# Gram products of a DLRM tower, one per sample in 32 columns of the array, with other constants and loads at the start

### What does this kernel compute?

```python
x = layer_norm(dense_t @ Wd.T, gd, bd)                      # 128 numbers per sample
y = layer_norm(einsum('bnd,ed->bne', sparse_t, Ws), gs, bs) # 26 x 128
y = layer_norm(einsum('bne,pn->bep', y, Wsi), gsi, bsi)     # 128 x 32
T = concatenate([x[:, None, :], swapaxes(y, 1, 2)], axis=1) # 33 x 128
Z = einsum('bnd,bmd->bnm', T, T)                            # 33 x 33 per sample
Zflat = Z[:, TRIL_I, TRIL_J]                                # 528 pairs below the diagonal
z = (layer_norm(Zflat @ Wl.T, gl, bl) * mask)               # 384 of 512 in use
h = relu(concatenate([z, r_dense_t], axis=1) @ W_top1 + b_top1)
h = relu(h @ W_top2 + b_top2)
y = h @ W_top3
```

### What does the change do?

- Gram product: 16 matmuls of a 128 x 32 stationary and a 128 x 34 moving operand for 16 samples, in place of four of 128 x 128 and 128 x 136. Sample j of four writes partitions 32j to 32j+31. Each sample's 32 rows in `tvec` are followed by its x and a row of ones. Each half `g` writes its own PSUM bank, and waits for the copy of two halves before in place of one.
- Copy: one of 128 x 136 in place of two of 128 x 512 and 128 x 32.
- DRAM: one write of 128 rows of 4,352 bytes for four steps in place of eight writes; 18 reads a part in place of 17.
- Start: `mix` is built by VectorE from a loaded `wrow`, in place of 13 matmuls with a loaded `spread`; the loads are issued from SP and ACT; the row numbers of the first block are loaded and offset first, by VectorE in place of GpSimd; a first Sqrt on ScalarE is issued early.
- End: the last four steps are written by SP alone in place of SP and ACT.

```diff
-TW = 4 * PJ + 8
+QW = PJ + 2
+TW = 4 * QW
-ND = PJ // 2
+ND = PJ // 2 + 1
...
 def write_pairs
-            r, i = slice(PJ * j, PJ * j + PJ), n % 2
-            at = pairs[4 * n + j]
-            engine.dma_start(at[0:PJ * PJ * TI].rearrange("(p f) -> p f", p=PJ),
-                             gram_now[r, i, j].rearrange("p q t -> p (q t)")).then_inc(s_gw[i], 16)
-            engine.dma_start(at[PJ * PJ * TI:].rearrange("(e q t) -> q e t", e=2, q=PJ),
-                             extra_now[r, i, 2 * j:2 * j + 2, :]).then_inc(s_gw[i], 16)
+            at = pairs[n * P * QW * TI:(n + 1) * P * QW * TI]
+            engine.dma_start(at.rearrange("(p f) -> p f", p=P),
+                             gram_now[:, n % 2].rearrange("p q t -> p (q t)")).then_inc(s_gw[n % 2], 16)
...
 SP, start
-            sp.dma_start(ids[:], a["ids"]).then_inc(s_ids, 16)
             sp.dma_start(base[:], a["c_base"]).then_inc(s_ids, 16)
-            sp.dma_start(ident, a["c_ident"]).then_inc(s_const, 16)
-            sp.dma_start(big, a["c_big"]).then_inc(s_const, 16)
-            sp.dma_start(wsd, a["Wsd"]).then_inc(s_const, 16)
             sp.dma_start(small[:], a["small"]).then_inc(s_const, 16)
             sp.dma_start(vecs[:], a["vecs"]).then_inc(s_const, 16)
-            sp.dma_start(spread, a["c_spread"]).then_inc(s_const, 16)
             sp.dma_start(bsr, a["bs"].to_broadcast([P, E])).then_inc(s_const, 16)
+            sp.dma_start(ids[:, 1:], a["ids"][:, 1:]).then_inc(s_more, 16)
...
 ACT, start
+            act.dma_start(ids[:, 0:1], a["ids"][:, 0:1]).then_inc(s_ids, 16)
+            act.dma_start(scaled[:].rearrange("p i g d -> p (i g d)")[:, 0:TILES * PJ], a["wrow"]).then_inc(s_mixw, 16)
+            act.dma_start(big, a["c_big"]).then_inc(s_mixw, 16)
+            act.dma_start(ident, a["c_ident"]).then_inc(s_const, 16)
+            act.dma_start(wsd, a["Wsd"]).then_inc(s_const, 16)
+            act.wait_ge(s_chain, 2)
+            nc.scalar.activation(std_x[:, 0:1], eps[:, 0:1], ACT.Sqrt)
...
 GpSimd, start
-            pool.wait_ge(s_ids, 32)
-            nc.gpsimd.tensor_tensor(ids[:]..., base[:]..., ALU.add).then_inc(s_idx, 1)
             pool.wait_ge(s_idx, 1)
...
 TensorE
-            for i in range(TILES):
-                mm = pe.matmul(ps_y[0][:, i * PJ:(i + 1) * PJ], spread[:, i, :], wsit[:], start=True, stop=True)
-            mm.then_inc(pp, 1)
...
 gram_y
-                if k + g:
-                    pe.wait_ge(a_z, 2 * k + g)
+                if k:
+                    pe.wait_ge(a_z, 2 * k + g - 1)
                 for t in range(4):
-                    tv = tvec[:, k % 2, g, t, :]
-                    mm = pe.matmul(ps_z[:, t // 2, (t % 2) * TW:(t % 2 + 1) * TW], tv[:, 0:4 * PJ], tv,
-                                   start=True, stop=True)
+                    for j in range(4):
+                        tv = tvec[:, k % 2, g, t, QW * j:QW * j + QW]
+                        mm = pe.matmul(ps_z[PJ * j:PJ * j + PJ, g, t * QW:(t + 1) * QW], tv[:, 0:PJ], tv,
+                                       start=True, stop=True)
                 mm.then_inc(s_z, 1)
...
 copy_gram
-                src = ps_z[:, :, 0:2 * TW].rearrange("p b (t q) -> p b t q", t=2)
-                nc.scalar.activation(
-                    gram_now[:, n % 2, :, :, at].rearrange("p j q (b t) -> p b t j q", b=2),
-                    src[:, :, :, 0:4 * PJ].rearrange("p b t (j q) -> p b t j q", j=4), ACT.Copy)
-                nc.scalar.activation(extra_now[:, n % 2, :, at].rearrange("p e (b t) -> p b t e", b=2),
-                                     src[:, :, :, 4 * PJ:TW], ACT.Copy).then_inc(a_z, 1)
+                nc.scalar.activation(gram_now[:, n % 2, :, at], ps_z[:, g, 0:TW].rearrange("p (t q) -> p q t", t=4),
+                                     ACT.Copy).then_inc(a_z, 1)
...
 last_pairs
-                act.wait_ge(a_z, 2 * ALL)
-                for j in range(2, 4):
-                    write_pairs(nc.scalar, ITERS * SUPERS - 1, j)
...
 VectorE, start
+            link(V.tensor_reduce(wmean, wrow, AX.X, ALU.add))
+            link(V.tensor_scalar(wmean, wmean, -1.0 / PJ, None, ALU.mult))
+            link(V.tensor_tensor(wrow, wrow, wmean.unsqueeze(2).to_broadcast([P, TILES, PJ]), ALU.add))
+            for w in range(WINDOW):
+                ins = V.tensor_tensor(mix[:, :, w, :], wrow, window[:, :, w:w + 1].to_broadcast([P, TILES, PJ]),
+                                      ALU.mult)
```

### What does the profiler show before the change?

How to read it: one execution, slowest core, us unless ns; L and a number is a source line. 1 busy time by engine, 2 the same in 40 slices (tenths; PEclk the granted TensorE clock), 3 DMA queues, 4 the chain that set the end, 5 groups by cost and what they waited for, 6 DMA issues and landing times.

```text
span 631.0 us, 9778 instructions
## 1 busy us (share of the span) xinstructions
PE 541.3 (86%) x3201; PEld 459.0 (73%) x3201; DVE 510.3 (81%) x975; ACT 460.3 (73%) x961; POOL 412.9 (65%) x426
## 2 busy tenths in 40 slices
PE   3868776877698989999989899999888999996688
PEld 2756665765586868887868789888677888874465
DVE  3698999878889898788999988888999988885231
ACT  0477887788677788788887888888787887884132
POOL 6777777777777777777777777777777777100100
PEclk9999999999899999999999899999999899999679
DMA  7211212322443212513132212322232114021200
GB/s 233 58 27 27 60 28 61 111 71 50 72 82 66 62 28 48 110 27 80 26 77 64 62 26 67 59 64 42 62 78 62 28 34 90 14 51 33 55 0 0
DMA packets 62865, 36.20 MB, mean 57 GB/s; under 512 B 51826, under 2 KB 52674, under 8 KB 62560
## 3 DMA queue, kind: packets, MB, share of 16 engines
q1 hardware_dynamic: 48223, 21.46, 14.0%
q0 software_dynamic: 13472, 13.75, 11.6%
q10 hardware_dynamic: 1120, 0.38, 0.2%
HBM read 26.62 MB, written 8.92 MB: 56 GB/s over the span
## 4 chain that ended last, share of the span: by engine, by line
PE 71%; ACT 10%; DVE 9%; issue 7%; DMA 1%; ACTq 1%; SPq 1%; DVEq 0%
PE ps_b L559 21%; PE ps_z L515 16%; PE ps_u L494 7%; PE ps_y L505 7%; PE ps_t L479 6%; PE ps_y L506 5%; ACT gram_now L688 3%; PE ps_t L471 2%; DVE tvec L951 1%; DVE var_y L942 1%; PE ps_b L617 1%; DVE upair L915 1%; ACT embt L656 1%; ACT upair L667 1%; PE ps_y L445 1%
## 5 line engine op out<-in xcount | busy, mean ns | idle before, releaser
L415 POOL DMA_INDIRECT emb<-in_table,ids x416 | 408.8, 983 | 126.8 <-issue 125.3
L688 ACT ACTIVATE gram_now<-ps_z 128x512 f32<-128x512 f32 x128 | 139.1, 1087 | 42.3 <-PE ps_z L515 40.2
L515 PE MATMUL ps_z<-tvec 128*128 128x136 f32 x1024 | 143.9, 284 | 5.4 <-DVE tvec L951 2.5
L515 PEld LDWEIGHTS ps_z<-tvec 128*128 128x128 f32 x1024 | 135.3, 193 | 13.8 <-issue 7.9
L674 ACT ACTIVATE ysq<-ps_y 128x512 f32<-128x512 f32 x128 | 76.0, 594 | 51.3 <-PE ps_y L506 51.2
L942 DVE TENSOR_REDUCE var_y<-ysq 128x16 f32<-128x512 f32 x128 | 86.2, 682 | 13.6 <-ACT ysq L674 11.4
L915 DVE TENSOR_TENSOR upair<-ps_u,upair 64x512 fp32r<-64x512 f32 x128 | 88.3, 690 | 10.8 <-ACT ushift L668 6.9
L505 PE MATMUL ps_y<-upair,wg_hi 128*128 128x512 f32 x128 | 62.4, 487 | 35.4 <-issue 32.1
L951 DVE TENSOR_TENSOR tvec<-ps_y,rstd_y 128x512 f32<-128x512 f32 x128 | 82.5, 686 | 2.2
L494 PE MATMUL ps_u<-mix,scaled 128*128 128x192 f32 (+4 forms) x512 | 83.0, 306 | 0.0
L667 ACT ACTIVATE upair<-ps_u 64x512 fp32r<-64x512 f32 x128 | 75.6, 591 | 4.3 <-PE ps_u L494 2.8
(11 more groups left out here) (147 smaller groups left out, 806.2 us busy)
## 6 DMA issues: line engine op xcount, KB each, us to landing
pairs<-gram_now SPq DMA_DIRECT2D x62, 128.0 KB
emb<-in_table,ids POOLq DMA_INDIRECT x416, 2.5
dense<-in_dense SPq DMA_DIRECT2D x8, 512.0 KB, 3.9
feat<-pairs SPq DMA_DIRECT2D x64, 32.0 KB
feat<-pairs SPq DMA_DIRECT2D x118, 16.0 KB
feat<-in_Wl SPq DMA_DIRECT2D x1, 1280.0 KB, 8.4
feat<-in_W SPq DMA_DIRECT2D x1, 1280.0 KB, 5.6
pairs<-extra_now SPq DMA_DIRECT2D x62, 8.0 KB
```

Of the source, the lines that this page charges most:

```text
L415: nc.gpsimd.indirect_dma_start(emb[it % 2][:, i, g, :], None, a["table"], bass.IndirectOffsetOnAxis(ap=ids[:, it, g, i:i + 1], axis=0),).t ...
L515: mm = pe.matmul(ps_z[:, t // 2, (t % 2) * TW:(t % 2 + 1) * TW], tv[:, 0:4 * PJ], tv, start=True, stop=True)
L688: nc.scalar.activation(gram_now[:, n % 2, :, :, at].rearrange("p j q (b t) -> p b t j q", b=2), src[:, :, :, 0:4 * PJ].rearrange("p b t (j ...
```

### What were the times without the change?

| what | before |
|---|---|
| median of the runs | 630.7 us |
| the profiled execution: its own time / its span | 632.8 us / 631.0 us |
| TensorE (PE) busy | 541.3 us (86%) |
| VectorE (DVE) busy | 510.3 us (81%) |
| ScalarE (ACT) busy | 460.3 us (73%) |
| GpSimd (POOL) busy | 412.9 us (65%) |
| mean granted TensorE clock | 0.973 |
| chain that ended last | PE 71%, ACT 10%, DVE 9%, issue 7% |

### Faster or slower?

Run time went up by 13.4%.

The changed kernel takes 713.97 us (median, 711.99 to 721.14) against 630.89 us: 13.4% slower (ratio 1.134, 95% interval 1.1256 to 1.1424). The profiled execution took 711.99 us, with a span of 710.2 us and a mean granted clock of 0.88.

A forecast was written before the change was run, and what follows sets the result against it. The prediction took TensorE to bound the middle and the gram product as unchanged. From 630.7 us it took 13 for handovers, 7 for the start and 4 for the end: 606.7, say 606 us, with paths to about 580 and 651 us.

The forecast's parts named there:

- paths to 580 and 651 us: Gram products: overlapping column groups give about 580 us; a fixed 40 ns for each narrow pass gives 651 us.
- TensorE bounds the middle: Steps in the middle: TensorE busy for 278.7 of 300 us, VectorE 264.5, ScalarE 239.2; a step takes about 8.5 us.
- The gram product is unchanged, 0.93 us a half: Gram passes on TensorE: 32 narrow passes at 29 ns each take as long as eight wide at 116 ns.
- The prediction's faster path: Gram passes: four column groups side by side, a half perhaps 0.5 us; up to 0.8 us a step, perhaps half let through.
- Shorter handovers, 13 us: TensorE's idle time between steps, 0.6 us a step: a third given back, 0.2 us x 64 = 13 us.
- start 7 us: Kernel start: losing the 26 passes on `spread` and some issues saves 7 us together, an estimate.
- end 4 us: Kernel end: losing two issuing stretches of ScalarE and two long copies saves 4 us, an estimate.
- The copy of a half: ScalarE's copies of a gram half: from 1.09 + 0.27 us to one of 136 elements, put at 0.35 us.
- The strongest way to the other side: Gram passes: a fixed 40 ns each, 0.35 us more in each of 128 halves, adds 45 us against 24 saved.

### Why was the prediction wrong?

It named a time of 606 us, faster than the 630.7 us before, and paths to 580 and 651 us; the kernel took 714 us.

**The main cause** is the shape of the reads of pairs from DRAM: 31 rows of `feat` a read instead of 32. One issue of 31 rows held SyncE for 2.46 or 1.24 us, by its size, in place of about 0.43 us, because its packets went out almost one by one, one every 10.3 ns in place of one every 2.5 ns (they filled 7.9% of the time of 16 DMA engines after and 31.0% before). The linear layer then waited for its input, and with it TensorE's program, in order, and all steps behind it: TensorE waited 98.4 us in place of 9.9 us. With 30 rows in each read and nothing else changed, the new kernel took 612.3 us, 102 us less. With 31 rows put into the kernel before, and nothing else, it took 727.3 us against 632.8 us. With all 31 rows read in two pieces of 16 and 15, it took 628.5 us. So the reads of 31 rows cost about 102 us, and the rest of the change is worth about 20 us. Those 20 us were seen only with one row of each read left out; with the whole computation kept, in two pieces, 4.3 us were left, less than 1%.

Point by point:

- *The step that failed: the sum had no term for the reads.* All its terms were for handovers, start and end, and it took the reads from DRAM as what they had been; they cost 102 us. The new row count stood in the diff, and no row of the trace before was read on how long an issue of a read holds SyncE (433 ns) or over how many DMA engines it spreads.
- *"TensorE bounds the middle": only half right.* TensorE was the busiest engine, but GpSimd's gathers set a floor beside it. Before, GpSimd was idle for 126.8 us, 125.3 us of it "issue", 0.30 us between every two gathers; at 1.28 us each on average it went through all 416, held up for only 1.2 us, in 534 us. Its 65% on the page looked like slack and was none. TensorE turned the last rows 19.6 us after the last gather had begun, which is about all that faster steps could bring.
- *"The gram product is unchanged, 0.93 us a half": wrong in size, in the kernel's favour.* 32 narrow passes took 0.39 us on the chain at the full granted clock, where eight wide ones took 0.89 us. Undone by itself, on the kernel with 30 rows, the narrow product was worth 6.9 us. The prediction's faster path, in which column groups overlap, had put a half at 0.5 us, which is near, but its worth at 26 us, down to 580 us; the gathers' pace let through about a quarter of that.
- *"Shorter handovers, 13 us", "start 7 us", "end 4 us": a sum of 24 us, of which 20 us came with 30 rows a read, but by luck in its parts.* The two traces, before and with 30 rows a read, divide the gain. The first gather began 1.7 us earlier (3.2 us in place of 4.9), all gathers together took 2.0 us less, the last turn of rows followed the last gather's start by 3.3 us in place of 19.6 (16.3 us), and from there to the end it took 69.5 us in place of 72.1 (2.6 us). That is 22.6 us between spans of 631.0 and 608.4 us. So the middle gave 18.3 us in place of 13, the start 1.7 us in place of 7 and the end 2.6 us in place of 4. TensorE's first turn came 3.8 us earlier, 15.5 in place of 19.3 us, but where the gathers set the pace only their own start counts. With the wide product put back, also with 30 rows a read, the middle gave 7.1 us by the same sum (gathers 3.0 us longer, the last turn 9.5 us behind); so in these executions the shorter handovers gave about half of their 13 us, and the narrow passes the rest of the middle. The copy of a half took 0.28 us, where the estimate had 0.35 us.
- *The strongest way to the other side was that narrow passes have a fixed cost of 40 ns (651 us).* They have none of that size: 32 passes in 0.39 us are 12 ns each, and 0.61 us in a stretch with a granted clock of 0.52 are 19 ns each. The time did end on the other side, but by another cause, and further out than the range went.

What stays open: the granted clock. It was 0.941 with 30 rows and narrow products, 0.964 with wide ones and 0.973 before. Whether the clock took back a part of the narrow products' gain wasn't tried. Also, only reads of 15, 16, 30, 31 and 32 rows were made: that their largest divisor up to 16 is what counts fits all five, but these runs don't show it for other counts.

### What carries over to other kernels?

Check the row count of every transfer that a layout change touches: a drop from 32 to 31 rows costs far more than a changed byte count shows, and two reads of 16 and 15 rows beat one of 31 by 85 us here. In a profile, look at how long the queue of the issuing engine is held by one issue, and at the queue's share of the 16 engines; a duration that grows with the number of short runs, here 10 ns for each, is a sign that they go out one by one. An engine that is 65% busy may be the floor: see whether its idle time is waits for others, or a fixed gap behind each of its instructions.

### What did the runs show of the hardware?

- The row count of a transfer decides how long its issue holds the sequencer. With 31 rows it was 2.46 us for 248 runs of 128 bytes and 1.24 us for 124; with 30 rows the median was 0.43 us for 240 runs and 0.41 us for 120. The first read of a stretch was short with 31 rows too (0.30 us, then 2.12, then 2.46), so an issue seems to wait until earlier reads have drained. ScalarE was held in the same way: a read's issue there took 2.34 us (median) with 31 rows and 0.44 us with 30. The cost lands on whatever the same engine has to issue next.
- Gram passes with 32 stationary and 34 moving columns, to four column groups in turn, took 12 ns each (0.39 us / 32) at a granted clock of 1.00, against 111 ns (0.89 us / 8) for passes of 128 x 128. The Trainium skill, page "TensorEngine Tiling (Array Packing)", section "Instruction Overhead", gives about 60 cycles for each matmul; 12 ns at 2.4 GHz are 29 cycles, half of that, so the trace doesn't agree with a cost of 60 cycles one after another, and the measurement decides. That passes to different column groups overlap would explain it; no run here sent the same passes to one group.
- TensorE was granted the lower clock level in the middle of a busy stretch. Windows of the kernel with 30 rows; the columns are the window, its length, busy us (x instructions) of PE, PEld, DVE, ACT and POOL, granted clock, DMA share and GB/s:

```profile
300.00:310.00 10.00, 7.62 (x97) 5.69 (x97) 9.47 (x18) 6.04 (x16) 7.56 (x9) 0.99 0.29 85
310.00:317.00 7.00, 6.93 (x57) 5.98 (x57) 6.25 (x14) 2.54 (x8) 5.17 (x7) 0.52 0.33 56
```

  From 310 to 317 us the granted clock was 0.52, close to 1.2 GHz, right after a stretch with TensorE busy for 7.62 of 10 us. A pass of the projection to 128 numbers took 0.43 us there and 0.24 us outside. Between 60 and 140 us, before any read of pairs, the granted clock was 0.89 with narrow products and 0.96 with wide ones.
